# Matmuls into an unread PSUM bank, placed in waits of TensorE

### What is the reference?

```python
x = x + L0_xattn(layernorm(x), ctx)   # 32 heads of 16, 8 kv heads, keys from the context
x = x + L0_ffn(layernorm(x))          # 64 routed experts of rank 8, top 16
x = x + L1_xattn(layernorm(x), ctx)   # 16 heads of 96, 4 kv heads, keys from context and latents
x = x + L1_ffn(x)                     # the int8 FFN:
    x = x * rsqrt(mean(x*x) + EPS) * rmsnorm_weight
    q, s = quant_act(x)               # s = max|x| / 127, q = round(x / s)
    gate = einsum('td,id->ti', q, Wgq) * s * wsg.T        # i = 1376
    up   = einsum('td,id->ti', q, Wuq) * s * wsu.T
    h = silu(gate) * up
    q2, s2 = quant_act(h)             # again a maximum over the whole row
    out = einsum('ti,di->td', q2, Wdq) * s2 * wsd.T
```

### Which lines change?

A helper `keep_busy(n)` issues n matmuls of 128 x 128 weights by 512 columns. They wait for nothing, signal nothing, and write a PSUM bank that nobody reads at that time. In the first attention 6 stand ahead of the wait for the loads and 2 behind each of the four last opening turns; in the second 5 stand ahead of the shift turn and 3 behind it; in the int8 FFN 17 stand ahead of the wait for the quantized input and 16 ahead of the wait for the quantized hidden values.

```diff
--- before.py
+++ after.py
@@ -123,6 +123,7 @@
 
 
     BEGUN, SOON = 4, 5
+    IDLE = 6, 2
     opening = [turn_of("M", 0, k) for k in range(FILLS)] + [turn_of("S", 0, 0)]
     opening += [turn_of("M", 1, k) for k in range(BEGUN)]
     scores, plan, k0 = [turn_of("P", 0, 0)], [], BEGUN
@@ -744,10 +745,17 @@
             spare_ops(0, 0, len(OPS), None)
             take_turn(opening[FILLS])
             spare_ops(1, 0, len(OPS) // 2, ("F", 0, 0))
+
+            def keep_busy(n):
+                for _ in range(n):
+                    pe.matmul(psum[:, OT, :], hT[:, 0, 0, 0:P], hT[:, 0, 0, 0:BANK], start=True, stop=True)
+
+            keep_busy(IDLE[0])
             pe.wait_ge(s_ones, 32)
             pe.wait_ge(s_kq, 2 * NKQ)
             for turn in opening[FILLS + 1:]:
                 take_turn(turn)
+                keep_busy(IDLE[1])
             score(0)
             spare_ops(1, len(OPS) // 2, len(OPS), None)
             for e in range(NE):
@@ -1229,6 +1237,7 @@
         return kind, g, k, MX + at % NMX, taken[at - NMX] if at >= NMX else None
 
     TS, TO = 10, 2
+    IDLE = 5, 3
     opening = [turn_of("M", 0, k) for k in range(JOBS)] + [turn_of("S", 0, 0)]
     plan = []
     for g in range(G):
@@ -1629,7 +1638,14 @@
                 else:
                     values(0, OPS[len(OPS) * (k - spread) // (JOBS - spread):len(OPS) * (k + 1 - spread) // (JOBS - spread)])
             values(1, OPS)
+
+            def keep_busy(n):
+                for _ in range(n):
+                    pe.matmul(psum[:, KBANK[1], :], hT[:, 0, 0, 0:P], hT[:, 0, 0, 0:BANK], start=True, stop=True)
+
+            keep_busy(IDLE[0])
             take_turn(opening[JOBS])
+            keep_busy(IDLE[1])
             pe.wait_ge(s_qlo, G)
             for e in range(NST - 1):
                 score(e)
@@ -1699,6 +1715,7 @@
         whole = lambda bank: psum[:, bank, :].bitcast(I16)
         low = lambda ap: ap.bitcast(F16)[:, 0::2]
         XT, UP, HT, Y = 6, 3, 1, (0, 7)
+        UNUSED, AHEAD = 7, (17, 16)
 
         s_out, s_pad, s_step = sem("out"), sem("pad"), sem("step")
         s_var, s_std, s_xq, s_xT, s_xTc = (sem(n) for n in ("var", "std", "xq", "xT", "xTc"))
@@ -1807,6 +1824,11 @@
 
         @block.tensor
         def _(pe):
+            def keep_busy(n):
+                for _ in range(n):
+                    pe.matmul(psum[:, UNUSED, :], wgT[:, 0, 0:P], wgT[:, 0, 0:BANK], start=True, stop=True)
+
+            keep_busy(AHEAD[0])
             pe.wait_ge(s_xq, 1)
             for c in range(DC):
                 ins = pe.transpose(half(XT)[:, c * P:(c + 1) * P], low(y[:, c * P:(c + 1) * P]), ident16)
@@ -1818,6 +1840,7 @@
                         ins = pe.matmul(psum[:, bank + n, 0:m], xqT[:, c, :], weights[:, c, a:a + m],
                                         start=c == 0, stop=c == DC - 1)
                     ins.then_inc(done, 1)
+            keep_busy(AHEAD[1])
             pe.wait_ge(s_pad, 1)
             for n in range(len(ICH)):
                 if n == 0:
```

### What did one profiled run look like?

One profiled execution on the slowest core, in us unless ns is written; L12 is line 12 of the kernel. 1 busy time (PEld: TensorE's weight loads), 2 busy tenths in 40 slices (PEclk: granted clock), 3 DMA queues, 4 the chain that ended last, 5 costly groups with the idle time before them and its releaser, 6 DMA issues. The chain is left out here.

```text
span 433.9 us, 7480 instructions; the slowest of 8 cores (424.7 to 433.9 us)
## 1 busy us (share of the span) xinstructions
PE 377.5 (87%) x2958; PEld 179.5 (41%) x2958; DVE 296.7 (68%) x460; ACT 252.8 (58%) x376; POOL 221.5 (51%) x245
## 2 busy tenths in 40 slices
PE   0599869999999999999988998886989998999764
PEld 0376513232323333333335547633444454555323
DVE  4949658988898787872026555974869989960354
ACT  1632326877777677769735225443777796897232
POOL 8207111976976676672120005989665665687020
PEclk9999969999999999999999999988999999999968
DMA  7928952011020111200000027320232221303200
GB/s 216 314 69 161 143 164 68 3 51 50 26 73 26 50 44 56 60 14 2 2 0 2 2 59 235 92 84 20 67 97 74 90 85 63 115 2 110 71 0 24
DMA packets 15333, 31.26 MB, mean 72 GB/s; under 512 B 1891, under 2 KB 4221, under 8 KB 15293
## 3 DMA queue, kind: packets, MB, share of 16 engines
q1 hardware_dynamic: 15299, 30.79, 25.2%
HBM read 29.17 MB, written 1.62 MB: 71 GB/s over the span
## 5 line engine op out<-in xcount | busy, mean ns | idle before, releaser
L525 DVE TENSOR_REDUCE a_mpart<-a_ps 128x2 f32<-128x1024 f32 x96 | 113.5, 1220 | 21.4 <-PE a_ps L648 20.2
L442 ACT ACTIVATE a_p<-a_ps 128x1024 f32<-128x1024 f32 (+1 forms) x104 | 104.7, 1022 | 39.2 <-PE a_ps L675 37.5
L1313 POOL TENSOR_TENSOR loan<-loan 128x512 f16<-128x512 f32 (+1 forms) x60 | 71.5, 1201 | 31.4 <-ACT loan L1397 30.5
L689 PE MATMUL a_ps<-a_p,a_v 128*32 128x256 f32 (+1 forms) x832 | 66.2, 391 | 0.2 <-ACT a_p L442 0.2
L1451 DVE TENSOR_REDUCE a_mpart<-a_ps 128x1 f32<-128x512 f32 (+1 forms) x64 | 39.1, 636 | 18.8 <-PE a_ps L1564 18.3
L1607 PE MATMUL a_ps<-loan,a_v 128*97 128x512 f16 (+1 forms) x180 | 49.1, 383 | 3.1 <-POOL loan L1313 3.0
L1593 PE MATMUL a_ps<-a_q,a_k 98*128 98x512 f16 (+1 forms) x180 | 50.6, 390 | 0.8 <-ACT a_q L1377 0.8
L1396 ACT ACTIVATE loan<-a_ps 128x512 f32<-128x512 f32 (+1 forms) x60 | 36.4, 606 | 22.2 <-PE a_ps L1607 20.0
L648 PE MATMUL a_ps<-a_k,a_q 64*128 64x512 f16 (+1 forms) x224 | 35.0, 345 | 8.7 <-issue 3.8
L675 PE MATMUL a_ps<-a_q,a_k 64*128 64x512 f16 (+1 forms) x208 | 41.2, 392 | 1.1 <-DVE a_mpart L525 0.8
L1397 ACT ACTIVATE loan<-a_ps 128x512 f16<-128x512 f32 (+1 forms) x60 | 36.3, 605 | 0.0
(11 more groups left out here) (237 smaller groups left out, 587.5 us busy)
## 6 DMA issues: line engine op xcount, KB each, us to landing
a_k<-in_ctxT SPq DMA_DIRECT2D x4, 800.5 KB, 12.9
a_aT<-in_wq SPq DMA_DIRECT2D x12, 256.0 KB, 2.7
a_stage<-in_wo SPq DMA_DIRECT2D x12, 256.0 KB, 2.8
f_raw<-in_Wd SPq DMA_DIRECT2D x4, 688.0 KB, 8.2
f_raw<-in_Wg SPq DMA_DIRECT2D x5, 512.0 KB, 3.7
f_raw<-in_Wu SPq DMA_DIRECT2D x5, 512.0 KB, 3.9
a_k<-a_k_parts SPq DMA_DIRECT2D x6, 200.1 KB, 7.9
a_v<-in_wq SPq DMA_DIRECT2D x1, 1024.0 KB, 15.2
```

The costliest lines, as they stand in the source:

```text
L442: act.activation(p_buf[0:n, e % NP, :, :], psum[0:n, bank:bank + 2, :], ACT.Exp, scale=float(HD) ** -0.5).then_inc(s_exp, 1)
L525: ins = dve.tensor_reduce(parts[:, :, m], psum[:, bank:bank + 2, 0:ln], AX, ALU.max)
L689: ins = pe.matmul(oT[row:row + VW, :], v_all[0:n, t, s * NG + g, :], p_buf[0:n, e % NP, s, r * QL:(r + 1) * QL], start=t == 0, stop=t == T ...
L1313: pool.tensor_tensor(p16[0:n, buf, 1, :], p32[0:n, buf, :], p16[0:n, buf, 0, :], ALU.subtract).then_inc(s_plo, 1)
```

### What were the times without the change?

| | |
|---|---|
| time, median of 3 runs | 436.98 us (436.8 to 439.16) |
| profiled execution | 435.99 us, span 433.9 us (slowest core), cores 424.7 to 433.9 us |
| PE, VectorE, ScalarE, GpSimd busy | 87%, 68%, 58%, 51% of the span |
| granted TensorE clock, 405 to 410 us | 1.00 |
| granted clock, 410 to 415, 415 to 420 us | 0.70, 0.62 |
| granted clock, 420 to 425, 425 to 434 us | 1.00, 0.81 |
| granted clock, 50 to 55, 55 to 60, 60 to 70 us | 1.00, 0.70, 0.81 |

### What was predicted before the run?

The prediction took PE to be on the path in the int8 FFN, slow after each long wait. FFN 3.0 us, first attention 0.5 and second 0 sum to 3.5 off 436.98, giving 433.5 us, range 431.6 to 436.2.

### What happened to the run time?

Change in run time: -1.0%.

The changed kernel took 432.29 us (median of 4 runs, 431.67 to 432.55) against 436.89 us: a ratio of 0.9897, 95% interval 0.9867 to 0.9926, faster by 1.0%.

What follows compares the result with a forecast made beforehand.

Steps and rivals of the forecast that it cites:

- The projections behind the first wait: Int8 FFN, after the quantized-input wait: 24 projection matmuls take 4.8 us instead of 6.39, saving 1.6, plus 0.2 from transposes.
- The second wait: Int8 FFN, behind the hidden-values wait: 22 matmuls fall from 3.29 to 2.5 us, transposes by some 0.4; 1.2 us.
- The sum of 3.0 us for the FFN: Int8 FFN at the kernel's end: 1.6 us from projections, 0.2 from transposes, 1.2 behind the second wait.
- The first attention: Load wait of 3.8 us: six matmuls leave some 2.5 idle, four maxima go at VectorE's pace; 0.5 us gain.
- The second attention: PE soon waits 3.0 us for GpSimd, which swallows what a faster start brings; gain 0.
- The danger: fillers at a low clock overrun the data: FFN input wait: 17 half-speed fillers take 7.6 us, overrun by 3.5; kernel 440 us; chance of over 0.5% slower 0.05.

### Why was the prediction right?

**The main cause is the TensorE clock in the int8 FFN.** PE idles 5.06 us while VectorE quantizes the input and 4.29 us while it finds the hidden maximum. Before, the granted clock fell from 1.00 to 0.50 (2.4 to 1.2 GHz) in both waits, and the matmuls behind them began at that level; on the core read it came back about 3 us into the 24 projection matmuls and 1.5 us into the last 22. With 17 and 16 matmuls into an unread bank it stayed at 1.00, and the stretch from the second attention's last add to the kernel's last add went from 22.31 us on average to 19.24 on every core. The whole change took 432.29 us against 436.89 (ratio 0.9897, interval 0.9867 to 0.9926). With these 33 fillers alone the kernel took 433.62 against 436.75 (0.9901, 0.9864 to 0.9938), 3.1 us less by the medians. With those of the attentions alone it took 436.34 (0.9992, 0.9964 to 1.0021). With as many fillers in the FFN of 16 columns, the first 17 over in 0.57 us, the stretch was 22.41 us again on average, in one execution: nothing gained.

The Trainium skill states the rule under "TensorE: Matmul & The Clock Gate", in "Why this matters for your kernels": long idle gaps of PE between bursts of matmuls bring the array back to its lower clock. The trace agrees: idle gaps of 5.06 and 4.29 us, and of 3.46 us with the short fillers, were each followed by matmuls at 0.50. For shorter gaps the runs go both ways: on one core of the changed kernel the clock fell behind a gap of 2.17 us, on another it held through 2.97.

Point by point:

- **The projections behind the first wait would fall from 6.39 to 4.8 us.** Right: 4.82. VectorE did follow, bank by bank: its scale for the hidden values came 1.57 us sooner behind the start of the projections. The transposes gave 0.21 us for 0.2.
- **The second wait would give 1.2 us.** A size was off: 0.83 us on the core that the sum was made for. The 22 matmuls took 2.62 us, not 2.5, so 0.66 us came from them. The eleven transposes fell from 1.33 to 0.96 us as predicted, but the matmuls that follow overlap them, and their start moved by 0.17 us only. So the FFN gave 2.59 us on that core.
- **The sum of 3.0 us for the FFN** met the mean of the cores, 3.07, and that is luck: it was 0.4 us too high for the core that it was read from, and this core had the shortest stretch before (21.84 us, others up to 22.92). After the change all have 19.24. What the fillers save therefore differs by core, from 2.59 to 3.69 us, mostly by the moment at which the clock had come back.
- **The first attention would give 0.5 us.** Off in the profile: the stretch behind its load wait shrank by 1.06 us on average. What was missed is that at the low clock PE, not VectorE, set the pace behind the four maxima: VectorE had stood idle 1.63 us there for PE, and 0.49 after the change. In the time, though, the attentions' fillers alone gave nothing that could be measured (436.34 us against 436.75), so neither 0.5 nor 1.06 us is confirmed there.
- **The second attention would give nothing, as PE soon waits for GpSimd.** Right in kind: the stretch up to the shift turn gained 0.21 us, and the wait for GpSimd stayed. It was 3.5 us on one core of the kernel with the attentions' fillers alone and 1.3 on another, and their loops took 123.31 and 118.63 us. What was missed is that the clock can fall in this wait, too: it was 0.66 from 290 to 300 us on the first core, 1.00 on the second. With GpSimd doing one pass per load of output weights in place of three, so that it was free early, no core was above 120.52. Which cores are held up differs between the profiled executions.
- **The danger: fillers at a low clock overrun the data.** It did not happen in the FFN of the profiled execution of the change. It was seen on one core with only the first wait filled: the stage's entry took 2.19 us for 1.03, and 17 fillers 5.52 us for 3.83. And on the slowest core of the change the first attention's wait for loads outlasted the fillers: the clock fell, two fillers took 1.04 us for 0.60, and the stretch behind the wait stayed at 199.66 us, 1.5 above the others.

The whole came out at 432.29 us for 433.5 predicted, 1.2 us lower. The FFN accounts for about 3.1 of the 4.6 us; the interval of the ratio, 3.2 to 5.8 us, is too wide to say whether the rest is the attentions' fillers or the scatter of loads and of the waits for GpSimd. That part stays open.

### What carries over to other kernels?

Where PE waits several microseconds for a short chain of another engine with a fixed length, and its next matmuls are on the path, matmuls into an unread bank are worth trying. Count them so that they end just before the data at full clock (3.83 us of a wait that has 4.03 left), and fill each wait by itself. Where the wait is for loads its length varies, and fillers can end too early or stand in the way of the real work; look at every core, since the clock falls on some and not on others. Then look for the waits that are left: here the one for GpSimd in the second attention.

### What did the runs show that was not expected?

- After the change the FFN took 19.23 to 19.25 us on all eight cores, where it had spread over 1.1 us. Most of the spread had been the moment at which the clock came back: the projections took 6.39 to 6.95 us by core before and 4.82 on every core after, the last 22 matmuls 3.29 to 3.57 and 2.62. On the core with 22.92 us, 0.38 us was a later entry into the stage.
- After the change the clock still falls in the second attention. From 290 to 305 us it was 0.77 on core 3, whose loop took the longest, 121.75 us, and 1.00 on core 7, whose loop took the shortest, 117.56. No run filled the waits there.

```profile
290.00:305.00 15.00, 11.46 (x49) 5.39 (x48) 10.03 (x16) 7.21 (x14) 11.58 (x12) 0.77 0.04 7
```

```profile
290.00:305.00 15.00, 12.76 (x66) 5.90 (x65) 12.94 (x20) 10.73 (x20) 14.41 (x14) 1.00 0.20 50
```

- A fill of 128 x 6144 half-precision elements by GpSimd took 5.21 us, and a VectorE operation on 128 x 2 elements that ran beside it took 4.04 us, ending with it; in the kernel before, that operation takes 0.17. The Trainium skill, "SBUF — State Buffer", section "SBUF: two separate sides", has an exclusive lock for the port pair that GpSimd and VectorE share, with the loser blocked; this row agrees, as the VectorE step began 1.19 us after the fill and ended with it.
- The wait at the entry of the FFN was 1.03 us on all cores of the changed kernel, but 2.19 us on one core of the kernel with only the first wait filled and 2.03 to 2.18 on three cores of the one with the attentions' fillers alone. The cause is open.
